# Cross attention: the maximum over tokens on TensorE, eight small products on ScalarE, two low parts earlier on VectorE

## The chip, the cores and the metric

The kernel runs on one core of a Trainium2 chip. Its engines run side by side, each with its own queue in program order, and wait for one another by semaphores: TensorE (PE; its weight loads are listed as PEld), VectorE (DVE), ScalarE (ACT), GpSimd (POOL) and SyncE (SP), which here issues the transfers. The metric is the device time of one launch, in microseconds (us).

## The reference, cut to what matters

Three layers follow one another, each added to its input: cross attention, self-attention, a mixture of 32 experts. Only the first is touched. For each of 16 batches, with c the normalized rows of x (128 tokens x 512) and q the context (2048 x 512):

```python
cq = einsum('bcd,bqd,d->bcq', c, q, w_cq) + b_cq
s = (c @ w_c + b_c)[:, :, None] + (q @ w_q + b_q)[:, None, :] + cq
a = softmax(s, axis=2)
c2q_att = einsum('bcq,bqd->bcd', a, q)
b_att = softmax(max(s, axis=2), axis=1)          # over the tokens
q2c_att = einsum('bc,bcd->bd', b_att, c)[:, None, :]
z = concatenate([c, c2q_att, c * c2q_att, c * q2c_att], -1) @ W_l.T + b_l
x = x + z
```

## The kernel before, in words

All products are made in three parts (`product`, lines 77 to 84): each float32 operand is split into a high part, rounded to a shorter format, and a low part, the rest; hi·hi, hi·lo and lo·hi are summed in PSUM. The high part is a copy on ScalarE (`high`, line 359 in the profile), the low part a subtraction on VectorE (`low`, line 490), in a few places on GpSimd (lines 328, 333).

Tokens lie on the 128 partitions. The context of a batch comes twice, 512 KB at a time, into four buffers `raw`: eight units "cols" (context transposed, for the scores) and eight units "rows" (for the weighted sum). Each unit is split into `ctx_hi` and `ctx_lo`, rings of eight slots that cols and rows share. A buffer of `raw` may be loaded again once VectorE has made the low part of what lay in it; a slot of the rings may be written again once TensorE has used it.

The work is a loop over batches, one step each, with an order written out by hand for each engine (`step` on PE, ACT, DVE, POOL and SP). A step of TensorE for batch b is: two transposes of probabilities (`turn_probs` 0 and 1), `project(0)` (c times its part of W), `gather(b, 0)` (weighted sum, first quarter: twelve products 512 wide), `sum_tokens` (five small products with the token weights `tok_exp`), `turn_probs(2)`, `gather(1)`, `turn_normed(b + 1)` (c of the next batch is transposed), `gather(2)`, `turn_probs(3)`, `project(3)` (c * q2c), `gather(3)`, then the four chunks of scores of batch b + 1 (`score`), with the transpose of c2q between the second and the third, and `project(1)` and `project(2)`.

What these wait for:

- `gather(g)` needs `probsT_lo` of quarter g: TensorE's transpose is copied by ScalarE (`probsT_high(g)`), then VectorE subtracts (`probsT_low(g)`, line 490, tile xa_probsT_lo).
- `turn_normed(b + 1)` needs `c` of the next batch: VectorE's `norm_moments`, two small operations on GpSimd (`inverse_spread`, lines 304 and 307), then VectorE's `norm` (line 514), which then also makes the dot product `row_dot` (line 516).
- `project(3)` needs c * q2c in its two parts: VectorE divides (`token_part`, lines 555 and 557) and makes four products of 128 x 128 (line 560), ScalarE the high part (`token_part_high`), GpSimd the low part (`token_part_low`, line 328).
- `score(b + 1, 0)` needs the weighted c of the next batch: ScalarE copies the transpose to `cT` (line 392), VectorE makes four products with a sum of 128 x 128 (`normed_weighted`, line 524), ScalarE the high part, VectorE the low part.
- `tok_exp` needs the largest of the 128 token maxima: GpSimd's `partition_all_reduce` (line 312), as soon as VectorE has `tok_max` (line 539); ScalarE makes the exponential right after those of the scores.
- `turn_probs(0)` needs the first exponentials (line 376), these the row maxima, these all four chunk maxima on VectorE; between the last chunk maxima stand low parts of rows, whose loads wait for buffers of `raw`.

On VectorE the step has, in this order: `probsT_low` 0 and 1, rows 6 and 7, sums, moments, `token_part`, `norm`, `probsT_low(2)`, cols 0 to 2 of the next batch, `normed_weighted`, cols 3, the low part of the weighted c, `probsT_low(3)`, cols 4 to 7, then maxima, rows and the parts of c2q.

## Time and profile before

| | us |
|---|---|
| median of three runs (1795.25 to 1806.26) | 1801.34 |
| the profiled execution's own time | 1805.52 |
| span of its trace | 1803.4 |
| TensorE busy, share of the span | 1547.5 (86%) |
| VectorE busy | 1184.1 (66%) |
| ScalarE busy | 890.0 (49%) |
| GpSimd busy | 522.3 (29%) |
| `partition_all_reduce`, 16 times | 18.5, mean 1.159 |
| `cq2c` products on VectorE (line 560), 64 times | 21.9 |
| `cw` products on VectorE (line 524), 64 times | 19.6 |

Cross attention fills the first 698 us of the span: the last result of VectorE (line 597) starts at 697.54. Busy time says how long an engine worked, not who set the time; for that, look at a step of TensorE and at what ended each of its idle times. In a row of order in time, the brackets at the end hold the idle time of that engine just before the row and what ended it.

### The profile page before, as it was taken

To read this page: it belongs to the slowest core of one execution; us is meant where nothing else is said; L and a number is where in the kernel's file an instruction comes from. 1 tells how busy PE (TensorE), PEld (TensorE's weight loads), DVE (VectorE), ACT (ScalarE), POOL (GpSimd) and SP (SyncE) were. 2 spreads that over 40 slices of the span, in tenths; PEclk is the share of its full clock that TensorE was granted. 3 is DMA by queue.
4 is the path that set the end of the run, shared out by engine and by line. 5 is a ranking of instruction groups with operands and counts; after the bars stand their busy time and mean duration, and the time that the engine had idled before them with its cause. 6 is when DMAs were issued, how large, how long until landed. Compare 5 with 4: busy or idle time off the path is not lost. (4 is left out here: it accounts for less than half of the span.)

```text
span 1803.4 us, 25504 instructions
## 1 busy us (share of the span) xinstructions
PE 1547.5 (86%) x7180; PEld 1243.6 (69%) x7180; DVE 1184.1 (66%) x1843; ACT 890.0 (49%) x1334; POOL 522.3 (29%) x470
## 2 busy tenths in 40 slices
PE   3899989999999994888997997998859999999765
PEld 2677777777777773676775776777648887787544
DVE  6888888878888872573274465546337777777654
ACT  5666665666666651451252243234116666666543
POOL 0111211111111112110430241051225666766333
PEclk9899999999999997877987996997879999999887
DMA  7766666666666653201001001000067999999776
GB/s 235 255 220 212 220 198 218 221 228 223 221 218 214 215 166 127 76 13 35 24 6 41 23 6 41 15 10 18 7 250 217 272 255 271 254 265 267 244 225 199
DMA packets 83325, 289.71 MB, mean 161 GB/s; under 512 B 14833, under 2 KB 15858, under 8 KB 76114
## 3 DMA queue, kind: packets, MB, share of 16 engines
q1 hardware_dynamic: 63282, 246.67, 40.1%
q0 software_dynamic: 20000, 42.55, 11.0%
q8 instruction: 18, 0.29, 0.1%
q14 instruction: 25, 0.20, 0.0%
HBM read 254.77 MB, written 34.41 MB: 160 GB/s over the span
## 5 line engine op out<-in xcount | busy, mean ns | idle before, releaser
L490 DVE TENSOR_TENSOR xa_ctx_lo<-xa_raw,xa_ctx_hi 128x1024 fp32r<-128x1024 f32 x256 | 320.7, 1279 | 52.9 <-ACT xa_ctx_hi L359 50.3
L359 ACT ACTIVATE xa_ctx_hi<-xa_raw 128x1024 fp32r<-128x1024 f32 x256 | 264.7, 1056 | 115.1 <-PE xa_summed L84 58.3
L1908 DVE TENSOR_TENSOR ex_w_lo<-ex_w_raw,ex_w_hi 128x1024 fp32r<-128x1024 f32 (+1 forms) x96 | 169.8, 1771 | 84.8 <-ACT ex_w_hi L1779 83.1
L82 PE MATMUL ex_up<-ex_w_hi,ex_xT_hi 128*128 128x512 f32 x320 | 139.9, 437 | 37.1 <-DVE ex_w_lo L1908 34.6
L1779 ACT ACTIVATE ex_w_hi<-ex_w_raw 128x1024 fp32r<-128x1024 f32 (+1 forms) x96 | 143.3, 1496 | 44.9 <-DMA ex_w_raw<-W_expert 44.9
L1728 POOL DMA_INDIRECT out<-ex_y,ex_near_pair x64 | 130.2, 2035 | 111.8 <-ACT ex_y L1813 56.9
L82 PE MATMUL xa_summed<-xa_ctx_hi,xa_probsT_hi 128*128 128x512 f32 x256 | 106.0, 414 | 47.1 <-DVE xa_probsT_lo L490 47.1
L83 PE MATMUL ex_up<-ex_w_lo,ex_xT_hi 128*128 128x512 f32 x320 | 131.9, 412 | 0.0
L84 PE MATMUL ex_up<-ex_w_hi,ex_xT_lo 128*128 128x512 f32 x320 | 131.9, 412 | 0.0
L312 POOL PARTITION_ALL_REDUCE xa_all_max<-xa_tok_max x16 | 18.5, 1159 | 361.6 <-DVE xa_tok_max L539 361.6
L82 PE MATMUL xa_scores<-xa_ctx_hi,xa_cw_hi 128*128 128x512 f32 x256 | 102.7, 401 | 7.6 <-DVE xa_cw_lo L490 7.6
L84 PE MATMUL xa_summed<-xa_ctx_hi,xa_probsT_lo 128*128 128x512 f32 x256 | 101.3, 396 | 0.0
L83 PE MATMUL xa_summed<-xa_ctx_lo,xa_probsT_hi 128*128 128x512 f32 x256 | 101.2, 395 | 0.0
L83 PE MATMUL xa_scores<-xa_ctx_lo,xa_cw_hi 128*128 128x512 f32 x256 | 100.9, 394 | 0.0
L84 PE MATMUL xa_scores<-xa_ctx_hi,xa_cw_lo 128*128 128x512 f32 x256 | 100.6, 393 | 0.0
L82 PEld LDWEIGHTS ex_up<-ex_w_hi,ex_xT_hi 128*128 128x128 f32 x320 | 63.6, 199 | 51.9 <-issue 40.2
L82 PEld LDWEIGHTS xa_summed<-xa_ctx_hi,xa_probsT_hi 128*128 128x128 f32 x256 | 49.0, 191 | 66.5 <-issue 51.1
L1179 DVE TENSOR_TENSOR sa_hT_lo<-sa_qkT,sa_hT_hi 32x512 fp32r<-32x512 f32 x32 | 34.6, 1083 | 90.4 <-ACT sa_hT_hi L1060 89.7
L1908 DVE TENSOR_TENSOR ex_xT_lo<-ex_turn,ex_xT_hi 128x512 fp32r<-128x512 f32 x81 | 55.6, 687 | 55.4 <-ACT ex_xT_hi L1779 55.3
L1005 POOL TENSOR_TENSOR sa_var_eps<-sa_mean_var,sa_eps_pow 128x1 f32<-128x1 f32 x32 | 6.1, 191 | 279.9 <-DVE sa_mean_var L1191 279.9
L1467 PE MATMUL sa_work<-sa_v,sa_probsT 128*128 128x33 f32 x512 | 75.2, 313 | 12.2 <-ACT sa_probsT L1060 12.2
L1467 PEld LDWEIGHTS sa_work<-sa_v,sa_probsT 128*128 128x128 f32 x512 | 73.1, 231 | 16.3 <-issue 12.5
(264 smaller groups left out, 4031.2 us busy)
## 6 DMA issues: line engine op xcount, KB each, us to landing
ex_w_raw<-W_expert SPq DMA_DIRECT2D x50, 1536.0 KB, 8.9
xa_raw<-ctx_cols SPq DMA_DIRECT2D x128, 512.0 KB, 4.7
xa_raw<-ctx_rows SPq DMA_DIRECT2D x128, 512.0 KB, 4.5
out<-sa_acc SPq DMA_DIRECT2D x18, 256.0 KB, 2.0
xa_x_in<-x SPq DMA_DIRECT2D x16, 256.0 KB, 5.0
xa_raw<-W_lT SPq DMA_DIRECT2D x8, 512.0 KB, 4.7
x_rows<-xa_x SPq DMA_DIRECT2D x16, 256.0 KB, 3.8
normed_rows<-sa_xn SPq DMA_DIRECT2D x16, 256.0 KB, 2.0
```

Source lines behind the costliest of these rows:

```text
L82: nc.tensor.matmul(out, sh, mh, start=first, stop=False)
L83: nc.tensor.matmul(out, sh, ml, start=False, stop=False)
L84: return nc.tensor.matmul(out, sl, mh, start=False, stop=last)
L312: nc.gpsimd.partition_all_reduce(all_max[:], tok_max[:], P, MAX_OVER_PARTITIONS).then_inc(all_max_done.sem, 1)
L359: return nc.scalar.activation(out, src, ACT.Copy)
L490: return V.tensor_tensor(out, raw, hi.bitcast(F32), ALU.subtract)
L1005: nc.gpsimd.tensor_tensor(var_eps[:], mean_var[:, 1:2], eps_pow[:, 0:1], ALU.add).then_inc(rstd_steps.sem, 1)
L1179: return V.tensor_tensor(out, raw, hi.bitcast(F32), ALU.subtract)
L1467: last = nc.tensor.matmul(work[h // 8][:, (h % 8) * VW:(h % 8 + 1) * VW], probsT[:, h, :], v[:, j, h, :], start=True, stop=True)
L1728: pool.indirect_dma_start(out, bass.IndirectOffsetOnAxis(ap=pairs, axis=0), y[:, u, :], None, compute_op=ALU.add).then_inc(added, 16)
L1779: return nc.scalar.activation(out, src, ACT.Copy)
L1908: return V.tensor_tensor(out, raw, hi.bitcast(F32), ALU.subtract)
```

## The change

It does three things, all in cross attention.

1. The maximum over the tokens: TensorE turns `tok_max` (a column of 128) into a row in PSUM after the first transpose of probabilities, VectorE takes the row's maximum after `probsT_low(0)`, and TensorE spreads it to all partitions by a product with ones after `project(0)`. ScalarE's `token_exp` moves behind the high parts of rows 6 and 7. GpSimd's reduction is gone.
2. The eight products of 128 x 128 of a step (`normed_weighted`, `token_part`) move from VectorE to ScalarE, each an activation with a scale, four of them also with a bias, read per partition.
3. On VectorE, `probsT_low(2)` now stands ahead of `norm`, and `probsT_low(3)` ahead of the low part of the weighted c and of cols 3. On ScalarE, cols 3 goes behind `probsT_high(3)`. On GpSimd, `inverse_spread` comes first, then `hold` (a copy of cT), then `x_plus_bias`.

VectorE, from the division by the token sum to the low part of cols 3. Before:

```order
L555 RECIPROCAL xa_tok_inv<-xa_scores 128x1
...
L557 TENSOR_SCALAR xa_q2c<-xa_scores,xa_tok_inv 128x4
...
L560 TENSOR_SCALAR xa_cq2c<-xa_cT,xa_q2c 128x128 x4
...
L514 TENSOR_SCALAR xa_c<-xa_x_in,xa_mean_var,xa_rstd 128x512
...
L516 ISA xa_cw,xa_row_dot<-xa_c,xa_w_c_rows 128x512
...
L490 TENSOR_TENSOR xa_probsT_lo<-xa_turn,xa_probsT_hi 128x512
...
L524 TENSOR_SCALAR xa_cw<-xa_cT,xa_w_cq_col,xa_w_q_col 128x128 x4
...
L490 TENSOR_TENSOR xa_ctx_lo<-xa_raw,xa_ctx_hi 128x1024
L490 TENSOR_TENSOR xa_cw_lo<-xa_cw,xa_cw_hi 128x512
L490 TENSOR_TENSOR xa_probsT_lo<-xa_turn,xa_probsT_hi 128x512
```

and now:

```order
L567 RECIPROCAL xa_tok_inv<-xa_scores 128x1
...
L569 TENSOR_SCALAR xa_q2c<-xa_scores,xa_tok_inv 128x4
...
L506 TENSOR_TENSOR xa_probsT_lo<-xa_turn,xa_probsT_hi 128x512
...
L530 TENSOR_SCALAR xa_c<-xa_x_in,xa_mean_var,xa_rstd 128x512
...
L532 ISA xa_cw,xa_row_dot<-xa_c,xa_w_c_rows 128x512
...
L506 TENSOR_TENSOR xa_ctx_lo<-xa_raw,xa_ctx_hi 128x1024
L506 TENSOR_TENSOR xa_probsT_lo<-xa_turn,xa_probsT_hi 128x512
L506 TENSOR_TENSOR xa_cw_lo<-xa_cw,xa_cw_hi 128x512
...
L506 TENSOR_TENSOR xa_ctx_lo<-xa_raw,xa_ctx_hi 128x1024
```

The first low part of probabilities (quarter 2) stood behind the four cq2c products, c and the dot product, and now stands ahead of c; the second (quarter 3) stood behind the four cw products, cols 3 and the low part of cw, and now follows cols 0 to 2 directly. Both groups of four products are gone here.

ScalarE, from the high part of c * q2c (in the change, from its four products) to the high part of quarter 3. Before:

```order
L359 ACTIVATE xa_cq2c_hi<-xa_cq2c 128x512
...
L359 ACTIVATE xa_ctx_hi<-xa_raw 128x1024
...
L392 ACTIVATE xa_cT<-xa_turn 128x512
L359 ACTIVATE xa_ctx_hi<-xa_raw 128x1024
...
L359 ACTIVATE xa_cT_hi<-xa_cT 128x512
...
L359 ACTIVATE xa_cw_hi<-xa_cw 128x512
...
L359 ACTIVATE xa_probsT_hi<-xa_turn 128x512
```

and now:

```order
L433 ACTIVATE xa_cq2c<-xa_cT,xa_q2c 128x128 x4
L358 ACTIVATE xa_cq2c_hi<-xa_cq2c 128x512
...
L358 ACTIVATE xa_ctx_hi<-xa_raw 128x1024
...
L391 ACTIVATE xa_cT<-xa_turn 128x512
...
L358 ACTIVATE xa_cT_hi<-xa_cT 128x512
...
L402 ACTIVATE xa_cw<-xa_cT,xa_w_q_col,xa_w_cq_col 128x128 x4
L358 ACTIVATE xa_cw_hi<-xa_cw 128x512
...
L358 ACTIVATE xa_probsT_hi<-xa_turn 128x512
L358 ACTIVATE xa_ctx_hi<-xa_raw 128x1024
```

The eight products stand here now, four ahead of cq2c_hi and four ahead of cw_hi; the high part of cols 3 (the second of the two ctx_hi rows before) has moved behind the high part of quarter 3.

The diff, with the declarations of semaphores and some wait lines left out:

```diff
+        all_max_ps = scores[:, 0, 16:17]
+        tok_max_row_ps = scores[0:1, 0, P:2 * P]
...
-            def token_maximum(b):
-                pool.wait_ge(tok_max_done.sem, tok_max_done.value(b, 1))
-                pool.nop(nofuse=True)
-                nc.gpsimd.partition_all_reduce(all_max[:], tok_max[:], P, MAX_OVER_PARTITIONS).then_inc(all_max_done.sem, 1)
...
             def hold(b):
                 pool.wait_ge(cT_done.sem, cT_done.value(b, 1))
+                pool.wait_ge(cc2q_done.sem, cc2q_done.value(b, 0))
                 pool.nop(nofuse=True)
                 nc.gpsimd.tensor_copy(cT_held[:], cT[:]).then_inc(held.sem, 1)
...
             def step(b, r, i, more):
-                token_maximum(b)
+                if more:
+                    inverse_spread(b + 1)
+                hold(b)
                 x_plus_bias(b, r, i)
-                hold(b)
-                if more:
-                    inverse_spread(b + 1)
                 token_part_low(b)
                 if more:
                     normed_low(b + 1)
...
             def token_exp(b):
                 act.wait_ge(all_max_done.sem, all_max_done.value(b, 1))
                 act.wait_ge(q2c_summed.sem, q2c_summed.value(b, 0))
-                nc.scalar.activation(tok_exp[:], all_max[:], ACT.Exp, bias=tok_max[:], scale=-1.0).then_inc(tok_exp_done.sem, 1)
+                nc.scalar.activation(tok_exp[:], all_max_ps, ACT.Exp, bias=tok_max[:], scale=-1.0).then_inc(tok_exp_done.sem, 1)
...
+            def normed_weighted(b):
+                act.wait_ge(cT_done.sem, cT_done.value(b, 1))
+                act.wait_ge(norm_steps.sem, norm_steps.value(b, 4))
+                for k in range(KD):
+                    nc.scalar.activation(cw[:, k * P:(k + 1) * P], cT[:, k * P:(k + 1) * P], ACT.Identity,
+                                         bias=w_q_col[:, k:k + 1], scale=w_cq_col[:, k:k + 1]).then_inc(cw_done.sem, 1)
...
+            def token_part(b):
+                act.wait_ge(q2c_steps.sem, q2c_steps.value(b, 2))
+                act.wait_ge(cc2q_lo_done.sem, cc2q_lo_done.value(b, 0))
+                for k in range(KD):
+                    nc.scalar.activation(cq2c[:, k * P:(k + 1) * P], cT[:, k * P:(k + 1) * P], ACT.Copy,
+                                         scale=q2c[:, k:k + 1]).then_inc(cq2c_done.sem, 1)
+
             def token_part_high(b):
-                act.wait_ge(q2c_steps.sem, q2c_steps.value(b, 2 + KD))
+                act.wait_ge(cq2c_done.sem, cq2c_done.value(b, KD))
                 act.wait_ge(z_done.sem, z_done.value(b, 0))
                 high(cq2c_hi[:], cq2c[:]).then_inc(cq2c_hi_done.sem, 1)
...
             exps(0)
-            token_exp(0)
...
                 probsT_high(b, 1)
                 rows_high(b, NU - 2)
                 rows_high(b, NU - 1)
+                token_exp(b)
                 if more:
                     cols_high(b + 1, 0)
                     cols_high(b + 1, 1)
                 probsT_high(b, 2)
+                token_part(b)
                 token_part_high(b)
                 if more:
                     cols_high(b + 1, 2)
                     normed_turned(b + 1)
-                    cols_high(b + 1, 3)
                     normed_high(b + 1)
+                    normed_weighted(b + 1)
                     normed_weighted_high(b + 1)
                 probsT_high(b, 3)
                 if more:
+                    cols_high(b + 1, 3)
                     cols_high(b + 1, 4)
                     cols_high(b + 1, 5)
                 weighted_out(b)
@@ -476,7 +493,6 @@
                     for h in range(3, NU - 2):
                         rows_high(b + 1, h)
                     exps(b + 1)
-                    token_exp(b + 1)
...
-            def normed_weighted(b):
-
-                dve.wait_ge(cT_done.sem, cT_done.value(b, 1))
-                dve.wait_ge(norm_steps.sem, norm_steps.value(b, 4))
-                for k in range(KD):
-                    V.tensor_scalar(cw[:, k * P:(k + 1) * P], cT[:, k * P:(k + 1) * P], w_cq_col[:, k:k + 1],
-                                    w_q_col[:, k:k + 1], ALU.mult, ALU.add).then_inc(cw_done.sem, 1)
...
+
+            def maximum_of_tokens(b):
+                dve.wait_ge(tok_max_turned.sem, tok_max_turned.value(b, 1))
+                V.reduce_max(max_row[:], tok_max_row_ps, AX.X).then_inc(max_row_done.sem, 1)
...
-            def token_part(b):
+            def token_mean(b):
 
                 dve.wait_ge(q2c_summed.sem, q2c_summed.value(b, 1))
                 V.reciprocal(tok_inv[:], tok_sum_ps).then_inc(q2c_steps.sem, 1)
                 dve.wait_ge(q2c_steps.sem, q2c_steps.value(b, 1))
                 V.tensor_scalar(q2c[:], q2c_ps, tok_inv[:], None, ALU.mult).then_inc(q2c_steps.sem, 1)
-                dve.wait_ge(q2c_steps.sem, q2c_steps.value(b, 2))
-                for k in range(KD):
-                    V.tensor_scalar(cq2c[:, k * P:(k + 1) * P], cT[:, k * P:(k + 1) * P], q2c[:, k:k + 1],
-                                    None, ALU.mult).then_inc(q2c_steps.sem, 1)
...
             def step(b, r, i, more):
                 probsT_low(b, 0)
+                maximum_of_tokens(b)
                 probsT_low(b, 1)
                 rows_low(b, NU - 2)
                 rows_low(b, NU - 1)
                 sums(b)
                 if more:
                     norm_moments(b + 1, 1 - r, i + r)
-                token_part(b)
+                token_mean(b)
+                probsT_low(b, 2)
                 if more:
                     norm(b + 1, 1 - r)
-                probsT_low(b, 2)
-                if more:
                     cols_low(b + 1, 0)
                     cols_low(b + 1, 1)
                     cols_low(b + 1, 2)
-                    normed_weighted(b + 1)
-                    cols_low(b + 1, 3)
+                probsT_low(b, 3)
+                if more:
                     normed_weighted_low(b + 1)
-                probsT_low(b, 3)
-                if more:
-                    for u in range(4, NU):
+                    for u in range(3, NU):
                         cols_low(b + 1, u)
...
+            def turn_token_maximum(b):
+                pe.wait_ge(tok_max_done.sem, tok_max_done.value(b, 1))
+                nc.tensor.transpose(tok_max_row_ps, tok_max[:], ident[:]).then_inc(tok_max_turned.sem, 1)
+
+            def spread_maximum(b):
+                pe.wait_ge(max_row_done.sem, max_row_done.value(b, 1))
+                nc.tensor.matmul(all_max_ps, ones[0:1, :], max_row[:], start=True, stop=True).then_inc(all_max_done.sem, 1)
...
             def step(b, more):
                 turn_probs(b, 0)
+                turn_token_maximum(b)
                 turn_probs(b, 1)
                 pe.wait_ge(x1_done.sem, x1_done.value(b, 0))
                 pe.wait_ge(cT_lo_done.sem, cT_lo_done.value(b, 1))
                 pe.wait_ge(weight_lo, KZ // NJ)
                 project(0, cT_hi, cT_lo, True, False).then_inc(c_projected.sem, 1)
+                spread_maximum(b)
                 gather(b, 0)
                 sum_tokens(b)
                 turn_probs(b, 2)
```

## Rows read from the trace of the kernel before

**Rows 1.** Fourteen steps: length; busy PE, PEld, DVE, ACT, POOL; clock; DMA; GB/s

```profile
90.37:664.32 573.95, 530.88 (x2494) 432.79 (x2493) 477.83 (x672) 352.46 (x504) 95.26 (x98) 1.00 0.66 217
```

**Rows 2.** Who waited for whom, same stretch: us in total, times, longest

```profile
PE xa_summed L82 <- DVE xa_probsT_lo L490: 39.6, 28, 1.6
PE xa_turn L655 <- DVE xa_c L514: 3.4, 4, 2.0
```

**Rows 3.** VectorE in order of time: start, length (us), instruction; step boundaries

```profile
90.37 0.27 DVE L539 TENSOR_SCALAR xa_tok_max<-xa_row_dot,xa_neg_max,xa_bias_sum 128x1 f32<-128x1 f32 x1
...
664.32 0.28 DVE L539 TENSOR_SCALAR xa_tok_max<-xa_row_dot,xa_neg_max,xa_bias_sum 128x1 f32<-128x1 f32 x1
```

**Rows 4.** TensorE in order of time, one step (in brackets: idle before, its end)

```profile
338.02 1.11 PE L682 MATMUL xa_turn<-xa_ident,xa_probs 128*128 128x128 f32 x8
...
344.85 1.03 PE L710 MATMUL xa_scores<-xa_tok_exp,xa_c 128*128 128x1 f32 x8
...
345.74 0.70 PE L682 MATMUL xa_turn<-xa_ident,xa_probs 128*128 128x128 f32 x4
...
349.01 0.60 PE L655 MATMUL xa_turn<-xa_ident,xa_c 128*128 128x128 f32 x4
...
350.81 0.49 PE L82 MATMUL xa_summed<-xa_ctx_hi,xa_probsT_hi 128*128 128x512 f32 x1 [1.20 <-DVE xa_probsT_lo L490]
...
358.67 0.49 PE L82 MATMUL xa_summed<-xa_ctx_hi,xa_probsT_hi 128*128 128x512 f32 x1 [1.59 <-DVE xa_probsT_lo L490]
```

**Rows 5.** VectorE in order of time, the same step and the end of the last

```profile
325.80 2.35 DVE L490 TENSOR_TENSOR xa_ctx_lo<-xa_raw,xa_ctx_hi 128x1024 fp32r<-128x1024 f32 x2
...
346.38 1.04 DVE L560 TENSOR_SCALAR xa_cq2c<-xa_cT,xa_q2c 128x128 f32<-128x128 f32 x4
347.71 0.55 DVE L514 TENSOR_SCALAR xa_c<-xa_x_in,xa_mean_var,xa_rstd 128x512 f32<-128x512 f32 x1 [0.29 <-POOL xa_rstd L307]
348.29 1.77 DVE L516 CUSTOM_DVE_ANT_0 xa_cw<-xa_c,xa_w_c_rows 128x512 f32<-128x512 f32 x1
...
350.00 0.68 DVE L490 TENSOR_TENSOR xa_probsT_lo<-xa_turn,xa_probsT_hi 128x512 fp32r<-128x512 f32 x1
350.60 4.57 DVE L490 TENSOR_TENSOR xa_ctx_lo<-xa_raw,xa_ctx_hi 128x1024 fp32r<-128x1024 f32 x3
355.09 1.10 DVE L524 TENSOR_SCALAR xa_cw<-xa_cT,xa_w_cq_col,xa_w_q_col 128x128 f32<-128x128 f32 x4
...
357.86 0.68 DVE L490 TENSOR_TENSOR xa_probsT_lo<-xa_turn,xa_probsT_hi 128x512 fp32r<-128x512 f32 x1
```

**Rows 6.** ScalarE in order of time, the same step and the end of the last

```profile
332.46 2.23 ACT L359 ACTIVATE xa_ctx_hi<-xa_raw 128x1024 fp32r<-128x1024 f32 x2 [1.49 <-DMA xa_raw<-ctx_rows]
335.61 0.69 ACT L376 ACTIVATE xa_probs<-xa_scores,xa_neg_max 128x512 f32<-128x512 f32 x1 [0.92 <-DVE xa_neg_max L537]
...
344.91 2.01 ACT L359 ACTIVATE xa_ctx_hi<-xa_raw 128x1024 fp32r<-128x1024 f32 x2 [3.16 <-PE xa_summed L84]
346.82 0.58 ACT L359 ACTIVATE xa_probsT_hi<-xa_turn 128x512 fp32r<-128x512 f32 x1
...
356.23 0.63 ACT L359 ACTIVATE xa_cw_hi<-xa_cw 128x512 fp32r<-128x512 f32 x1 [4.01 <-DVE xa_cw L524]
```

**Rows 7.** GpSimd in order of time, the same step

```profile
344.92 1.27 POOL L318 TENSOR_TENSOR xa_x_bias<-xa_x_in,xa_b_l_rows 128x512 f32<-128x512 f32 x1 [7.66 <-DVE xa_mean_var L509]
...
348.23 1.29 POOL L328 TENSOR_TENSOR xa_cq2c_lo<-xa_cq2c,xa_cq2c_hi 128x512 fp32r<-128x512 f32 x1 [0.55 <-ACT xa_cq2c_hi L359]
```

**Rows 8.** VectorE in order of time, a later step

```profile
509.16 2.29 DVE L560 TENSOR_SCALAR xa_cq2c<-xa_cT,xa_q2c 128x128 f32<-128x128 f32 x4
```

**Rows 9.** GpSimd in order of time, that later step

```profile
509.46 1.34 POOL L318 TENSOR_TENSOR xa_x_bias<-xa_x_in,xa_b_l_rows 128x512 f32<-128x512 f32 x1 [9.02 <-issue]
```

**Rows 10.** ScalarE by line and shape: busy us, mean ns, idle before

```profile
L407 ACT ACTIVATE xa_c2q<-xa_summed,xa_row_inv 128x512 f32<-128x512 f32 x16 | 11.0, 688 | 38.1 <-PE xa_summed L84 38.1
L1060 ACT ACTIVATE sa_wg_hi<-sa_wg_raw 128x128 fp32r<-128x128 f32 x1 | 0.3, 309 | 17.1 <-DMA sa_wg_raw<-W_g 17.1
```

More of the change, by code:

```diff
@@ L24 @@
 U32 = mybir.dt.uint32
-MAX_OVER_PARTITIONS = bass.bass_isa.ReduceOp.max
 P = 128
```

14 lines of the change are left out of this document (9 added, 5 removed).

## Prediction

> **What bounds the kernel now.** I read the busy times of cross attention first, then the waits, then one step engine by engine. In fourteen whole steps, between the token maxima at 90.37 and 664.32 [rows 3], 573.95 us passed, 41.0 a step, and TensorE was busy for 530.88 of them at a granted clock of 1.00, the level of 2.4 GHz [rows 1]. VectorE and ScalarE were busy for 477.83 and 352.46. So TensorE sets the pace, and its idle time, 573.95 - 530.88 = 43.07 or 3.07 a step, is what a reordering can win here. The waits say where it lies: 39.6 us in 28 waits of `gather` for low parts of probabilities, two in each step, and 3.4 us in four waits of `turn_normed` for c [rows 2]. These make 43.0: nothing else holds TensorE. In the step that I follow, `gather(2)` came 1.20 late and `gather(3)` 1.59 late [rows 4].
>
> Why they are late stands on VectorE [rows 5]. The low part for `gather(2)` started at 350.00, behind four cq2c products (1.04), c (0.55) and the dot product (1.77), though ScalarE had its high part by 346.82 + 0.58 = 347.40 [rows 6]. The low part for `gather(3)` started at 357.86, behind cols 0 to 2 (4.57), the cw products (1.10), cols 3 and the low part of cw; its high part was late too, since ScalarE had stood still for 4.01 us until VectorE's cw was there [rows 6].
>
> **The change, part by part.** I move the rows of this step to the new order; times are those of the trace before.
>
> *The maximum.* TensorE gains a transpose and a one-column product in a queue that has no idle time there, so a gain is excluded. Four transposes took 0.60, or 0.15 each; the four products of `sum_tokens` took 345.74 - 344.85 = 0.89, or 0.22 each [rows 4]. I take 0.4 a step; the ends are 0.25 and, if each costs as much as a whole group of four transposes, 1.2. The Trainium skill, page VectorE: DVE Perf Modes, section Rules for kernel authors, says to reduce along partitions on GpSimd, which speaks against this part. The sum goes by the rows above.
>
> The new wait, `spread_maximum` for VectorE's row maximum, holds `gather(0)` behind it, but is met. ScalarE was idle for 3.16 us before 344.91, hence done with its two copies and rows 6 and 7 (about 2.01 for two units) by 341.75, and with the copies by 339.7 [rows 6]. VectorE then needs 0.68 for its low part and at most 0.55 (c, four times as wide) for the maximum: 341.0 at the latest. `project(0)` starts at 338.02 + 1.11 and lasts 2.8 (from 345.74 to 349.01 lie four transposes and twelve such products), so it ends at 341.9. `token_exp` falls into ScalarE's idle 3.16 us, before its reader at 344.85 + 0.4. GpSimd's reduction was under other work; leaving it out wins nothing by itself.
>
> *The first low part.* With `gather(0)` 0.4 later, ScalarE's high part is there at 347.8, the low part at 348.5. `gather(2)` arrives at 350.81 - 1.20 + 0.4 = 350.0, so its wait goes, with 1.5 to spare. What is late next is c, now behind this low part: 348.5 + 0.55 = 349.05. It no longer waits for GpSimd, where `inverse_spread` stood behind `x_plus_bias` (1.27) [rows 7] and now stands first; `hold` and `x_plus_bias` end some 0.8 later, and their readers are at the end of the step. `turn_normed` arrives at 349.01 + 0.4 = 349.4, so 0.35 is left.
>
> *The second low part.* From the end of c (348.26) to that of cols 2 (355.17) VectorE took 6.9, of which 0.6 was the first low part [rows 5]. So cols 2 now ends at 349.05 + 6.3 = 355.35. ScalarE's high part must be there by then. Its new products lie between 0.309 (128 x 128, no pointer) and 0.688 (128 x 512, with a scale by pointer) [rows 10]. The pointer is worth 0.688 - 0.58 = 0.11, the price of the same width without one [rows 6]. I take 0.42 for cq2c and 0.53 for cw (two pointers), near the lower end, since the width is that of its row: 1.7 and 2.1 for four. From 347.8: cq2c 1.7, its high part 0.63, cols 2 1.0, cT and its high part 1.2, cw 2.1, its high part 0.63, then the high part of quarter 3, 0.58: 355.6. The low part ends at 356.3. `gather(3)` arrives at 358.67 - 1.59 - 1.20 + 0.4 = 356.3. So this wait goes too, with nothing to spare. `project(3)`, 2.8 earlier at 353.5, needs GpSimd's low part: 350.1 + 1.29 = 351.4, in time. By the Trainium skill, page ScalarE: Activation LUTs, section What ACT_TABLE_LOAD costs, a 128-wide activation with one pointer takes 0.39, with two 0.48, and neighbours overlap by 0.09; by that, the eight would take 2.9 instead of 3.8, and no run here shows it yet.
>
> *What binds next.* Taken alone this makes 3.07 - 0.4 = 2.67 a step. But the exponentials have their own chain. The first ended at 335.61 + 0.69 = 336.3, and `turn_probs(0)` took it at 338.02: 1.7 of slack. They hang on rows 4, for whose transfer ScalarE waited 1.49 until 332.46 [rows 6]; that load goes out when the low part of rows 0 is done (about 326.97, first of two at 325.80 [rows 5]), hence some 5.5 earlier. Rows 0 comes behind cols 7, and cols 7 is loaded into the buffer that the low part of cols 3 frees. That low part ended at 355.09 + 1.10 + 1.14 = 357.3; now it follows the quarter's low part and that of cw: 356.3 + 0.6 + 1.14 = 358.0, 0.7 later. With 5.0 to 5.5 for the load and 1.0 for its high part, cols 7 is ready at 364.0 to 364.5, about as before. So the exponentials come hardly earlier, 0.2 to 0.6 by my reckoning, while TensorE would come 2.67 earlier with 1.7 of slack: a wait of 0.4 to 0.8 takes the place of part of what was won. I take 0.55.
>
> **Sum.** 3.07 - 0.4 - 0.55 = 2.1 a step; 14 x 2.1 = 29.4. The two steps outside that stretch I count at +1 and -0.4. So 30 us less than the profiled execution's 1805.5, or 1775.5; that execution was 4.2 above the median of the runs, 1801.34, from which I forecast 1771. About 1% (18 us) is what a measurement of this kernel can tell from no change.
>
> **The rivals.**
>
> 1. *The loads don't bind.* If they land sooner or the low parts of cols come sooner, 2.67 a step or, with 0.25 for TensorE's additions, 2.8 remains: 14 x 2.8 + 1 = 40, or 1761. For it: VectorE loses eight products that took 2.1 in this step. Chance 0.15.
>
> 2. *The products on ScalarE are dear.* At 0.688 each the eight take 5.5 instead of 3.8. The high part of quarter 3 comes 1.7 later, and `gather(3)` waits 1.7: 2.1 - 1.7 = 0.4 a step, and 1.2 at half that excess: 6 to 17 us, 1785 to 1795. Against it: the width in rows 10. The Trainium skill, page ScalarE: Activation LUTs, section Rules for kernel authors, tells to do multiplications and additions on VectorE, not here; it speaks for this rival. Chance 0.17.
>
> 3. *c takes the place of the low part.* c now hangs on ScalarE's two units of cols ahead of the high part; 2.4 later there, and `turn_normed` waits 2.1, which leaves nothing: 1801. Four steps with a wait for c [rows 2] speak for it, the 0.35 to spare too; against it, those waits came with four cq2c products of 2.29 beside GpSimd's `x_plus_bias` [rows 8, 9] against 1.04 [rows 5], and these products have left VectorE. Chance 0.10.
>
> 4. *Slower: GpSimd holds VectorE up ahead of cols 3.* Rows 8 and 9 show the price: a GpSimd instruction of 1.34 made VectorE's products 1.25 longer. The dot product's 1.77 lies beside another one of 1.29 [rows 5, 7]. The order of both engines is new, and ahead of cols 3 nothing is spare: what falls there passes through load and rows to the exponentials undiminished. Three such blocks more are 3.75 a step against 2.1 won, 1.65 x 14 = 23 us slower, 1824. It decides from 3.4 us (2.1 + 1.3) on, with cols 3 done later than 361.4. The Trainium skill, page SBUF — State Buffer, section Who interferes with whom, calls the ports that the two share an exclusive lock, and the rows just named agree. Against it: two of the blocks are paid in the 6.3 already. Chance 0.08.
>
> That the order of the engines changes as the diff says is seen in the order itself, so that is no rival.
>
> **Chances and range.** The forecast, 1764 to 1782, has 0.50. Faster by over 1% (below 1783): 0.50, 0.15 of the first rival and a third of the second, 0.70. Within 1%: 0.22. Slower: 0.08. The range 1757 to 1792 leaves out the dearest end of rival 2 and rivals 3 and 4 above, and little below.
>
> **What would show it.** In the profile after: the 39.6 us of waits for low parts nearly gone; in their place waits of `turn_probs` for the exponentials of about half a us a step; ScalarE's 128 x 128 products at 0.4 to 0.55; its idle 4.01 before cw_hi gone; TensorE's two additions at 0.4; a step of 38.9. What would make me wrong: waits for c (rival 3), `gather(3)` still waiting for a high part (rival 2), longer cols on VectorE beside GpSimd (rival 4), or no wait for exponentials at all (rival 1).

## The result, and the profile after

The changed kernel takes 1776.24 us (median of 4 runs, 1771.99 to 1784.03) against 1803.8 of the kernel before (4 runs, 1795.25 to 1810.47): 0.985 of it, with a 95% interval of 0.9814 to 0.9885. The forecast was 1771, the range 1757 to 1792. The profiled execution after is the median one, 1776.24, with a span of 1774.4.

The fourteen whole steps now lie between the token maxima at 89.81 and 638.31. Stretch and busy times there, columns as in [rows 1]:

```profile
89.81:638.31 548.50, 538.96 (x2536) 434.07 (x2535) 447.11 (x574) 390.76 (x616) 98.39 (x85) 1.00 0.68 227
```

A step takes 548.50 / 14 = 39.18 instead of 41.0. TensorE is idle for 548.50 - 538.96 = 9.54, or 0.68 a step instead of 3.08. The waits of TensorE in that stretch, as in [rows 2]:

```profile
PE xa_turn L687 <- ACT xa_probs L375: 6.1, 14, 0.4
PE xa_projected L81 <- DVE xa_c2qT_lo L506: 2.8, 5, 0.7
```

No wait for a low part of probabilities is left, and none for c. The exponentials are waited for in each step, as forecast. The waits for `c2qT_lo`, late in a step, were not forecast. Fourteen steps give back 14 x (41.00 - 39.18) = 25.5 of the 29.3 between the two profiled executions (1805.5 and 1776.2).

One step in order of time, TensorE first, as in [rows 4]:

```profile
325.05 0.74 PE L687 MATMUL xa_turn<-xa_ident,xa_probs 128*128 128x128 f32 x4 [0.44 <-ACT xa_probs L375]
325.63 0.27 PE L693 MATMUL xa_scores<-xa_ident,xa_tok_max 128*1 128x128 f32 x1
325.74 0.65 PE L687 MATMUL xa_turn<-xa_ident,xa_probs 128*128 128x128 f32 x4
...
329.20 0.38 PE L697 MATMUL xa_scores<-xa_max_row,xa_ones 1*128 1x1 f32 x2
329.50 0.50 PE L81 MATMUL xa_summed<-xa_ctx_hi,xa_probsT_hi 128*128 128x512 f32 x1
```

The wait for the exponentials is the 0.44 at 325.05. The new transpose (L693) moved the next instruction by 0.11, the new product (L697) by 0.30. VectorE, as in [rows 5]:

```profile
335.06 0.69 DVE L506 TENSOR_TENSOR xa_probsT_lo<-xa_turn,xa_probsT_hi 128x512 fp32r<-128x512 f32 x1 [1.08 <-ACT xa_probsT_hi L358]
335.67 0.54 DVE L530 TENSOR_SCALAR xa_c<-xa_x_in,xa_mean_var,xa_rstd 128x512 f32<-128x512 f32 x1
336.24 0.69 DVE L532 CUSTOM_DVE_ANT_0 xa_cw<-xa_c,xa_w_c_rows 128x512 f32<-128x512 f32 x1
...
336.86 5.70 DVE L506 TENSOR_TENSOR xa_ctx_lo<-xa_raw,xa_ctx_hi 128x1024 fp32r<-128x1024 f32 x3
342.48 0.68 DVE L506 TENSOR_TENSOR xa_probsT_lo<-xa_turn,xa_probsT_hi 128x512 fp32r<-128x512 f32 x1
...
343.68 3.48 DVE L506 TENSOR_TENSOR xa_ctx_lo<-xa_raw,xa_ctx_hi 128x1024 fp32r<-128x1024 f32 x3
```

ScalarE, as in [rows 6]:

```profile
334.93 1.27 ACT L433 ACTIVATE xa_cq2c<-xa_cT,xa_q2c 128x128 f32<-128x128 f32 x4
...
339.04 1.64 ACT L402 ACTIVATE xa_cw<-xa_cT,xa_w_q_col,xa_w_cq_col 128x128 f32<-128x128 f32 x4
```

GpSimd, as in [rows 7], with the two subtractions that now run beside cols 0 to 2:

```profile
337.00 2.23 POOL L328 TENSOR_TENSOR xa_cq2c_lo<-xa_cq2c,xa_cq2c_hi 128x512 fp32r<-128x512 f32 x1 [1.71 <-ACT xa_cq2c_hi L358]
339.28 2.20 POOL L333 TENSOR_TENSOR xa_cT_lo<-xa_cT,xa_cT_hi 128x512 fp32r<-128x512 f32 x1
```

The dot product takes 0.69 instead of 1.77, ScalarE's four products 1.27 and 1.64. But cols 0 to 2 take 5.70 instead of 4.57, while GpSimd's two subtractions, 2.23 and 2.20, lie beside them; cols 3 to 5 (343.68), with nothing of GpSimd beside them, take 3.48.

### The profile page after: what moved, and what is told of

It is laid out like the page before. It is cut to its first block and busy times, and to the rows that moved or that the text cites. A ratio compares the mean times of both kernels' runs of the same rounds, so it can differ in the third digit from the quotient of the medians.

```text
span 1774.4 us, 25544 instructions
## 1 busy us (share of the span) xinstructions
PE 1553.0 (88%) x7228; PEld 1240.6 (70%) x7228; DVE 1150.6 (65%) x1731; ACT 933.9 (53%) x1462; POOL 526.7 (30%) x454
## 5 line engine op out<-in xcount | busy, mean ns | idle before, releaser
L506 DVE TENSOR_TENSOR xa_ctx_lo<-xa_raw,xa_ctx_hi 128x1024 fp32r<-128x1024 f32 x256 | 338.7, 1349 | 59.5 <-ACT xa_ctx_hi L358 58.8
L1923 DVE TENSOR_TENSOR ex_w_lo<-ex_w_raw,ex_w_hi 128x1024 fp32r<-128x1024 f32 (+1 forms) x96 | 169.8, 1771 | 83.3 <-ACT ex_w_hi L1794 82.0
L1743 POOL DMA_INDIRECT out<-ex_y,ex_near_pair x64 | 138.7, 2167 | 110.9 <-ACT ex_y L1828 52.1
L1482 PE MATMUL sa_work<-sa_v,sa_probsT 128*128 128x33 f32 x512 | 70.5, 302 | 12.2 <-ACT sa_probsT L1075 12.2
L1482 PEld LDWEIGHTS sa_work<-sa_v,sa_probsT 128*128 128x128 f32 x512 | 68.5, 219 | 16.4 <-issue 12.5
L1740 POOL DMA_INDIRECT ex_xg<-normed_rows,ex_near_pair x64 | 72.1, 1126 | 21.2 <-issue 19.2
```

The source lines that it names most:

```text
L506: return V.tensor_tensor(out, raw, hi.bitcast(F32), ALU.subtract)
L1482: last = nc.tensor.matmul(work[h // 8][:, (h % 8) * VW:(h % 8 + 1) * VW], probsT[:, h, :], v[:, j, h, :], start=True, stop=True)
L1740: pool.indirect_dma_start(xg[:, u, :], None, normed, bass.IndirectOffsetOnAxis(ap=pairs, axis=0)).then_inc(gathered[u], 16)
L1743: pool.indirect_dma_start(out, bass.IndirectOffsetOnAxis(ap=pairs, axis=0), y[:, u, :], None, compute_op=ALU.add).then_inc(added, 16)
L1923: return V.tensor_tensor(out, raw, hi.bitcast(F32), ALU.subtract)
```

## The experiments

The change has three parts: the maximum on TensorE, the products on ScalarE, and the order (low parts sooner, `cols_high` 3 later on ScalarE, GpSimd's work rearranged). The table has all eight ways to switch them on or off. Each kernel was timed against the one before on its chip (medians of before: 1802.8 to 1805.6); us is the median, the step the mean of the fourteen steps of its profiled execution, the waits TensorE's idle time in such a step. In every kernel with any of the edits `token_exp` stands where the change has it (behind the high parts of rows 6 and 7), so the rows differ from "before" by that as well. Small differences are read from the step: the layers behind cross attention, the same code in all kernels, took 1097 to 1109 us in the fourteen profiled executions.

| kernel | maximum | products | order | us | ratio to before | step | waits |
|---|---|---|---|---|---|---|---|
| before | – | – | – | 1803.8 | 1 | 41.00 | 3.08 |
| e5 | yes | – | – | 1803.55 | 0.9988 (0.9960 to 1.0015) | 40.83 | 1.78 |
| e9 | – | yes | – | 1792.05 | 0.9939 (0.9916 to 0.9961) | 40.28 | 2.20 |
| e10 | – | – | yes | 1827.28 | 1.0133 (1.0100 to 1.0166) | 42.57 | 3.58 |
| e3 | yes | yes | – | 1767.59 | 0.9791 (0.9759 to 0.9823) | 38.52 | 0.58 |
| e1 | yes | – | yes | 1823.02 | 1.0096 (1.0069 to 1.0123) | 42.22 | 2.94 |
| e2 | – | yes | yes | 1788.07 | 0.9907 (0.9879 to 0.9935) | 39.95 | 1.85 |
| the change | yes | yes | yes | 1776.24 | 0.9850 (0.9814 to 0.9885) | 39.18 | 0.68 |

### e1 to e3: one part undone

`e1_products_back` (products on VectorE):

```
-            def token_part(b):                      # ScalarE
-                    nc.scalar.activation(cq2c[...], cT[...], ACT.Copy, scale=q2c[:, k:k + 1])...
+            def token_part(b):                      # VectorE, behind probsT_low(b, 2)
+                    V.tensor_scalar(cq2c[...], cT[...], q2c[:, k:k + 1], None, ALU.mult)...
...
+                    cols_low(b + 1, 2)
+                    normed_weighted(b + 1)
                 probsT_low(b, 3)
```

Expected: 

> The change, but with the eight 128 x 128 products of a step back on VectorE (the four of cq2c behind the first low part, the four of cw behind cols 2). Step after the change: 39.18 us. Theory (VectorE's row of work ahead of the second low part and of cols 3 sets the step, through the load of cols 7, rows 0 and rows 4 to the exponentials): the products put 2.1 to 3.4 us back into it; c comes late for its transpose by 0.7 to 1.9, the second low part and the exponentials by about 2; a step of 41.0 to 41.8, 25 to 38 us slower than the change, about the time of the kernel before. Rival (the new order of the two low parts did it alone): a step within 0.3 of 39.18, within 5 us of the change.

It took 47 us more than the change. The waits of TensorE:

```profile
PE xa_summed L81 <- DVE xa_probsT_lo L488: 35.7, 14, 2.6
PE xa_turn L658 <- DVE xa_c L512: 4.5, 14, 0.3
```

`gather(3)` waits 2.55 in each step. The direction is the theory's, the path is not: the exponentials, which it had about 2 late, are waited for in three steps only (1.0 us in all), and c comes 0.3 late instead of 0.7 to 1.9. Beside 2.26 more of idle time in a step there are 0.78 more of busy time for the same instructions (549.94 against 538.96 in fourteen steps); that lies in the clock, as e5 will show.

`e2_max_back` (the reduction back on GpSimd, first in its step; products and order as in the change):

```
+                token_maximum(b)                    # GpSimd, first in the step
-                maximum_of_tokens(b)                # VectorE
-                turn_token_maximum(b)               # TensorE
-                spread_maximum(b)
```

Expected: 

> The change, but with the token maximum back on GpSimd (its reduction first in GpSimd's step; token_exp stays where the change has it). Theory: TensorE's transpose and one-column product cost 0.4 to 0.5 us a step and lie inside the loop that sets the step, so it goes to 38.7, with the wait for the exponentials still about 0.4; 5 to 8 us faster than the change. Rival (GpSimd's reduction was in the way, and leaving it out paid for TensorE's two): a step of 39.2 or more, no gain.

It took 11.8 us more than the change: the theory, which was the prediction's, fell. A step became 0.77 longer although TensorE had less to do (busy for 533.43 in fourteen steps). A wait is back in it:

```profile
PE xa_summed L82 <- DVE xa_probsT_lo L509: 14.4, 14, 1.3
```

`e3_order_back` (the old order; products on ScalarE, maximum on TensorE):

```
-                probsT_low(b, 2)                    # VectorE
                 if more:
                     norm(b + 1, 1 - r)
+                probsT_low(b, 2)
...
+                    cols_low(b + 1, 3)
+                    normed_weighted_low(b + 1)
                 probsT_low(b, 3)
```

Expected: 

> The change, but with the old order: on VectorE the low part of quarter 2 behind norm, that of quarter 3 behind cols 3 and the low part of cw; on ScalarE cols 3 ahead of cT_hi; on GpSimd x_plus_bias and hold ahead of inverse_spread. Theory: gather(3) waits again, 1 to 1.8 us, gather(2) at most 0.3, c some tenths; the wait for the exponentials goes, since cols 3 comes earlier; a step of 39.8 to 40.6, 8 to 18 us slower than the change. Rival (moving the products did it alone): a step within 0.3 of 39.18.

It fell too: 1767.59, 8.7 us less than the change. One wait of TensorE is left, and the exponentials are in time:

```profile
PE xa_summed L81 <- DVE xa_probsT_lo L506: 8.1, 14, 0.6
```

That is 0.58 in each step: with the other two parts in place, the old order already has the low part for quarter 2 in time, and what it loses on quarter 3 is less than what the new one loses on the exponentials and `c2qT_lo`. The idle times alone don't say how much less:

```profile
90.09:629.35 539.26, 531.15 (x2533) 434.93 (x2532) 444.92 (x574) 391.01 (x617) 86.99 (x84) 1.00 0.68 231
```

Of the 0.66 by which a step is shorter than the change's, 0.10 is idle time; the rest is TensorE's busy time for the same instructions (531.15 against 538.96), which no run here takes apart.

### e9, e10, e5: one part alone

`e9_products_only` and `e10_order_only` are the kernel before with the edits of the change for that part alone.

Expected of e9: 

> The kernel before with the eight small products on ScalarE alone; the maximum stays on GpSimd, the order of the low parts is the old one. Theory (the reduction still keeps GpSimd until some 9 us after the token maximum, so c comes as late as before; VectorE has 2.1 less to do ahead of the low part for the third quarter): the wait of gather(2) stays at 0.9 to 1.3, that of gather(3) falls from 1.6 to 0.3 to 0.7, a step 39.7 to 40.3 and the whole 10 to 18 us faster than before. Rival (products without the other parts win nothing, as the maximum alone): gather(3) still waits 1.3 or more, within 6 us of before. Second rival (the products are the whole gain): both waits under 0.6, 1767 to 1775.

The time came out as the theory had it (10.7 us faster), but not by its waits: both of `gather` stay, at 0.2 to 1.7, and seven steps wait for c. GpSimd and VectorE in one step:

```profile
329.12 1.16 POOL L313 PARTITION_ALL_REDUCE xa_all_max<-xa_tok_max  x1 [21.34 <-DVE xa_tok_max L550]
338.26 1.27 POOL L319 TENSOR_TENSOR xa_x_bias<-xa_x_in,xa_b_l_rows 128x512 f32<-128x512 f32 x1 [7.99 <-DVE xa_mean_var L528]
...
340.39 0.59 POOL L308 TENSOR_TENSOR xa_rstd<-xa_var_eps,xa_eps_pow 128x1 f32<-128x1 f32 x1
```

```profile
341.02 0.55 DVE L533 TENSOR_SCALAR xa_c<-xa_x_in,xa_mean_var,xa_rstd 128x512 f32<-128x512 f32 x1 [1.47 <-POOL xa_rstd L308]
```

GpSimd's next instruction after the reduction starts 9.1 us after the reduction's start, and VectorE then stands still for 1.47, waiting for `rstd`.

Expected of e10: 

> The kernel before with the new order alone (low part for quarter 2 ahead of c, that for quarter 3 ahead of the columns of unit 3, GpSimd's work in the new order); products on VectorE, the maximum on GpSimd. Theory (the order only trades one wait for another): the wait of gather(2) vanishes, that of gather(3) is 2.3 or more and waits for c appear in most steps; after so long a wait the granted clock falls to 0.5 in several steps; 8 to 28 us slower than before. Rival (the prediction's: low parts sooner remove TensorE's waits): both waits together under 2, 5 to 15 us faster than before.

It went as the theory says, 24.5 us slower. TensorE's waits:

```profile
PE xa_summed L82 <- DVE xa_probsT_lo L491: 35.8, 14, 2.6
PE xa_turn L656 <- DVE xa_c L515: 12.9, 14, 1.8
```

`gather(2)` no longer waits, as the prediction argued, but the second low part comes 2.6 late and c up to 1.8: the order alone moves the lateness on.

`e5_max_only` is the kernel before with the maximum's edit alone.

Expected: 

> The kernel before with one part of the change alone: the token maximum by a transpose and a product on TensorE and a maximum on VectorE; all products stay on VectorE, the order of the low parts and of GpSimd's work is the old one. Theory (the reduction keeps GpSimd for about 9 us of a step though its record shows 1.16, and VectorE's shared work with it): GpSimd's x_plus_bias comes right after x1 instead of 6 us later, the four waits for c vanish, the products of cq2c take about 1.04 each in all steps, the wait of the third gather stays at about 1.5, TensorE gets 0.5 more to do; a step 40.2 to 40.5 and the whole 7 to 12 us faster than before. Rival (the reduction lay beside other work and its removal wins nothing): TensorE's addition alone counts, a step 41.4, about 6 us slower than before.

The mechanism is the theory's, the time lies between the two: 0.9988 (0.996 to 1.0015). The waits for c and for `gather(2)` are gone, but `gather(3)` waits 1.78 in each step, and behind that wait the clock falls. One such place on TensorE, and stretches of the same trace (a step without a fall, the fall, a step with one):

```profile
318.61 0.49 PE L81 MATMUL xa_summed<-xa_ctx_hi,xa_probsT_hi 128*128 128x512 f32 x1 [1.79 <-DVE xa_probsT_lo L487]
...
319.69 0.63 PE L82 MATMUL xa_summed<-xa_ctx_lo,xa_probsT_hi 128*128 128x512 f32 x1
320.12 0.63 PE L83 MATMUL xa_summed<-xa_ctx_hi,xa_probsT_lo 128*128 128x512 f32 x1
```

```profile
256.27:296.47 40.20, 38.40 (x185) 31.45 (x184) 33.12 (x49) 25.21 (x36) 5.87 (x6) 1.00 0.68 220
319.50:323.00 3.50, 3.50 (x10) 2.72 (x9) 1.25 (x2) 0.00 (x0) 0.00 (x0) 0.51 0.87 205
296.47:337.45 40.98, 39.19 (x181) 31.93 (x180) 32.91 (x50) 25.21 (x37) 5.86 (x6) 0.96 0.67 219
```

From 319.5 the granted clock is 0.51, the lower of the two levels (1.2 GHz), and a product follows the last one after 0.43 instead of 0.23. Ten of the fourteen steps have such a fall; they take 41.25 on the mean, the other four 39.78. The wait is 1.78 to 1.80 in all fourteen, so its length alone does not decide. e10 has eleven falls, e1 ten and e9 two; the change has none. The kernel before has one, and that stands not behind its waits of up to 1.65 for low parts but behind its longest wait, for c:

```profile
513.93 1.11 PE L655 MATMUL xa_turn<-xa_ident,xa_c 128*128 128x128 f32 x4 [1.98 <-DVE xa_c L514]
```

```profile
513.90:517.40 3.50, 3.24 (x9) 2.46 (x10) 3.50 (x6) 2.06 (x3) 0.12 (x1) 0.51 0.00 0
```

The wait has its cause on ScalarE:

```profile
357.65 0.63 ACT L357 ACTIVATE xa_cw_hi<-xa_cw 128x512 fp32r<-128x512 f32 x1 [2.76 <-DVE xa_cw L521]
358.19 0.58 ACT L357 ACTIVATE xa_probsT_hi<-xa_turn 128x512 fp32r<-128x512 f32 x1
```

The high part for quarter 3 (358.19) stands behind that of cw, and this waits 2.76 for VectorE's cw products, which stand behind cols 0 to 2.

### e7 and e8: what the reduction occupies

Both are the change with a reduction whose result nobody reads:

```
+            def idle_reduction():
+                nc.gpsimd.partition_all_reduce(idle_max[:], eps_pow[:, 0:1], P, MAX_OVER_PARTITIONS)
...
             def step(b, r, i, more):
+                pool.wait_ge(tok_max_done.sem, tok_max_done.value(b, 1))     # e7: first in the step
+                idle_reduction()
...
                     normed_low(b + 1)
+                    idle_reduction()                                         # e8: last, instead
```

Expected of e7: 

> The change with one more instruction: a maximum over partitions on GpSimd as before's, of constants and with an output that nobody reads, first in GpSimd's part of a step, behind the token maximum of VectorE. Theory (the reduction occupies GpSimd itself for far longer than its record): GpSimd's next instruction starts 8 to 9.5 us after the reduction's start, x_plus_bias and the low parts of cq2c and cT are pushed back, a step 40.2 to 40.8 and the whole 14 to 22 us slower than the change. Rival (what the reduction cost came through the engines that waited for its result): a step within 0.3 of the change's 39.18.

```profile
331.99 1.16 POOL L316 PARTITION_ALL_REDUCE xa_idle_max<-xa_eps_pow  x1 [22.86 <-DVE xa_tok_max L555]
341.35 0.18 POOL L310 TENSOR_TENSOR xa_var_eps<-xa_mean_var,xa_eps_pow 128x1 f32<-128x1 f32 x1 [8.20 <-issue]
```

```profile
339.62 0.18 DVE L533 BATCH_NORM_AGGREGATE xa_mean_var<-xa_stats 128x2 f32<-128x6 f32 x1
```

The record of the reduction is 1.16 long; the next instruction starts 9.36 after its start, and 1.55 after `mean_var`, the last thing that it needed, was done (339.62 + 0.18). A step takes 40.02, a little under the range, the kernel 1790.69, 14.4 us more than the change: the theory holds for the time lost. But it isn't every instruction that comes late. In the last batch, where no `inverse_spread` follows, the copy `hold` comes next:

```profile
652.40 1.16 POOL L316 PARTITION_ALL_REDUCE xa_idle_max<-xa_eps_pow  x1 [23.47 <-DVE xa_tok_max L555]
653.45 0.67 POOL L328 COPY xa_cT_held<-xa_cT 128x512 f32<-128x512 f32 x1
661.20 1.27 POOL L322 TENSOR_TENSOR xa_x_bias<-xa_x_in,xa_b_l_rows 128x512 f32<-128x512 f32 x1 [7.08 <-issue]
```

It starts 1.05 after the reduction's start, and the addition behind it 8.80 after; e2 and e10 show the same in their last batch. So the reduction itself need not be at work for 9 us; what holds the first addition behind it stays open.

Expected of e8: 

> The change with the same unused maximum over partitions, now last in GpSimd's part of a step, where GpSimd has nothing to do for some 20 us. Theory (the reduction occupies GpSimd and nothing else): it lies in GpSimd's idle time, a step 39.0 to 39.35, the whole within 2 us of the change. Rival (while it runs it holds up VectorE, ScalarE or the loads): a step more than 0.4 longer, the whole over 6 us slower.

```profile
351.56 0.38 POOL L316 PARTITION_ALL_REDUCE xa_idle_max<-xa_eps_pow  x1 [6.20 <-issue]
```

Here 6.20 of idle time lie ahead of a record of 0.38; what lies behind it can't be seen, since GpSimd's next instruction waits for the next batch. The step, 39.37, is just over the expectation's 39.35, and the median, 1781.81, 5.6 us over the change where at most 2 were expected, with intervals that overlap (0.9852 to 0.9924 against 0.9814 to 0.9885). The same instruction costs more where GpSimd has work behind it; whether the place at the end is quite free stays open.

### e4, e6, e11, e12: what still waits

`e4_cols3_first` is the change with one line moved, and `e6_cols3_cT_later` has, besides, a wait on GpSimd ahead of its second subtraction, that for cT:

```
                 probsT_low(b, 3)
                 if more:
+                    cols_low(b + 1, 3)              # VectorE; e4 and e6
                     normed_weighted_low(b + 1)
...
                 if more:
+                    pool.wait_ge(lo_done.sem, lo_done.value(b + 1, NU - 2))     # GpSimd; e6
                     normed_low(b + 1)
```

Expected of e4: 

> The change, with one swap on VectorE: cols 3 ahead of the low part of cw. Theory (the exponentials are late because the buffer for cols 7 comes free 0.6 too late): low part of cols 3 done 0.6 earlier, ScalarE's wait for cols 7 shorter by 0.4 to 0.6, the wait of turn_probs for the exponentials from 0.44 to under 0.1, a step of 38.6 to 38.8, 5 to 8 us faster than the change. Rival (the transfers as a whole are at their rate, so earlier issue doesn't bring them sooner): step and wait unchanged within 0.1.

1767.43, 8.8 us less than the change; the exponentials are waited for in six steps instead of fourteen. So that wait does hang on the low part of cols 3, for the greater part: 0.17 a step is left where under 0.1 was expected. The waits for `c2qT_lo` are gone as well.

Expected of e6: 

> The change with two things moved: the low part of the columns of unit 3 ahead of that of cw, as in e4_cols3_first, and GpSimd's two subtractions (the low parts of cq2c and cT) held until VectorE has made the low parts of the columns of units 0 to 5. Theory (the three subtractions of cols 0 to 2 take 5.7 us because GpSimd's run beside them): these three take about 4.6, all waits of TensorE in a step are under 0.1, a step 38.2 to 38.5, 1 to 4 us faster than e4 (1763 to 1766). Rival (TensorE's own work is already all that counts in e4): within 1 us of e4.

The expectation speaks of two subtractions; the edit holds only the second, and the first (cq2c) still lies beside cols 0 to 2. The three low parts in e4, then the three and GpSimd's two in e6:

```profile
334.50 5.70 DVE L506 TENSOR_TENSOR xa_ctx_lo<-xa_raw,xa_ctx_hi 128x1024 fp32r<-128x1024 f32 x3
```

```profile
328.44 4.59 DVE L507 TENSOR_TENSOR xa_ctx_lo<-xa_raw,xa_ctx_hi 128x1024 fp32r<-128x1024 f32 x3
```

```profile
328.58 2.23 POOL L328 TENSOR_TENSOR xa_cq2c_lo<-xa_cq2c,xa_cq2c_hi 128x512 fp32r<-128x512 f32 x1 [1.92 <-ACT xa_cq2c_hi L359]
339.12 1.31 POOL L333 TENSOR_TENSOR xa_cT_lo<-xa_cT,xa_cT_hi 128x512 fp32r<-128x512 f32 x1 [8.31 <-DVE xa_ctx_lo L507]
```

So the three take 5.70 with two subtractions of GpSimd beside them, 4.59 with one and, as cols 3 to 5 of the change show, 3.48 with none: each costs VectorE 1.1. A subtraction of GpSimd takes 2.2 beside them and 1.31 alone. The fourteen steps of e6:

```profile
87.54:620.66 533.12, 531.86 (x2541) 437.30 (x2540) 442.18 (x575) 391.34 (x617) 85.83 (x85) 1.00 0.71 234
```

TensorE is idle for 1.3 us in 533, a step takes 38.08 (e4 38.43), and 1761.58 (0.9774, 0.9732 to 0.9815) is the least of all kernels run, 14.7 us under the change and 5.9 under e4, whose interval (0.9758 to 0.9824) overlaps. The mechanism is the theory's, with one subtraction instead of two; that e6 is the faster of the two kernels is not settled.

`e11_max_low3_first` keeps the products on VectorE and takes the wait of e5 away (the edit against e5):

```
                     normed_high(b + 1)              # ScalarE
-                    normed_weighted_high(b + 1)
                 probsT_high(b, 3)
                 if more:
+                    normed_weighted_high(b + 1)
...
                     cols_low(b + 1, 2)              # VectorE
+                probsT_low(b, 3)
+                if more:
                     normed_weighted(b + 1)
                     cols_low(b + 1, 3)
                     normed_weighted_low(b + 1)
-                probsT_low(b, 3)
-                if more:
```

Expected: 

> e5_max_only with two things moved: ScalarE's high part for quarter 3 ahead of that of cw, and VectorE's low part for quarter 3 ahead of the cw products and the columns of unit 3. Products stay on VectorE. Theory (in e5 the wait of 1.78 for this low part costs itself and, behind it, 1.1 us of half-speed clock in 10 of 14 steps): the wait is under 0.3, the clock stays at 1.0 in 12 or more of the 14 steps, a step 38.8 to 39.5 and the whole 22 to 34 us faster than e5. Rival (the clock falls for another reason): the wait goes and the clock still falls in 6 steps or more, a step over 39.6.

1765.06 (0.9799, 0.9763 to 0.9835): 38.5 us less than e5 by two moved calls, more than expected; not one of the fourteen steps has a fall of the clock. The waits in its fourteen steps:

```profile
PE xa_turn L684 <- ACT xa_probs L374: 5.3, 13, 0.4
PE xa_projected L81 <- DVE xa_c2qT_lo L487: 0.9, 3, 0.4
```

A step went from 40.83 to 38.54. Of these 2.29 us, 1.31 are idle time (1.78 - 0.47); the rest, 0.97, is busy time (546.60 against 533.06 in fourteen steps) and fits the clock (10 x 1.47 / 14 = 1.05).

`e12_max_cols3_low3` puts cols 3 ahead of that low part (the edit against e11):

```
                     cols_low(b + 1, 2)
+                    cols_low(b + 1, 3)
                 probsT_low(b, 3)
                 if more:
                     normed_weighted(b + 1)
-                    cols_low(b + 1, 3)
```

Expected: 

> e11_max_low3_first with one thing moved: the low part of the columns of unit 3 ahead of the low part for quarter 3 on VectorE (in e11 it stood behind that and the cw products, and VectorE waited 0.66 ahead of it); products on VectorE. Theory (the wait for the exponentials, 0.4 in a step of e11, hangs on the load into the buffer that this low part frees): cols 3 comes 2.4 earlier, that wait goes in most steps, gather(3) still doesn't wait (its low part comes 0.5 later with 1.2 to spare), a step 37.9 to 38.2, 3 to 7 us faster than e11: 1758 to 1762, level with the fastest so far (e6). Rival (the exponentials hang on something else): the wait stays at 0.4, within 2 us of e11's 1765.

```profile
PE xa_summed L81 <- DVE xa_probsT_lo L487: 3.9, 14, 0.3
PE xa_turn L684 <- ACT xa_probs L374: 1.4, 5, 0.4
```

```profile
336.57 6.21 DVE L487 TENSOR_TENSOR xa_ctx_lo<-xa_raw,xa_ctx_hi 128x1024 fp32r<-128x1024 f32 x4
342.70 0.68 DVE L487 TENSOR_TENSOR xa_probsT_lo<-xa_turn,xa_probsT_hi 128x512 fp32r<-128x512 f32 x1
```

The exponentials are in time in nine steps, as the theory says, but cols 0 to 3 take 6.21 beside GpSimd's work, the low part starts at 342.70, and `gather(3)` waits 0.28 in each step: one wait for another, a step of 38.63 against 38.54. The 7.5 us between the medians (intervals 0.98 to 0.9849 and 0.9763 to 0.9835) are more than these steps account for (1.2). In the two profiled executions, 8.0 apart, 6.4 lie behind cross attention (1096.9 in e11, 1103.3 in e12), where the code is the same, so they don't tell the two kernels apart.

## Why the prediction was right, point by point

- **What bounds.** Right: of 3.08 us of idle time a step 0.68 are left, and the gain is theirs, less what TensorE has to do in addition.
- **TensorE's additions, 0.4.** Right: 0.11 and 0.30.
- **"GpSimd's reduction was under other work; leaving it out wins nothing by itself."** This step failed. In [rows 7] `x_plus_bias` starts at 344.92, though the last of its two conditions in the code, VectorE's sum x for the batch before, was met at 339.0; the row names `mean_var`, for which `x_plus_bias` doesn't wait. That sum, and the reduction of that step, before:

```profile
338.31 0.69 DVE L597 TENSOR_TENSOR xa_x<-xa_projected,xa_x_bias 128x512 f32<-128x512 f32 x1 [1.30 <-PE xa_projected L84]
```

```profile
336.09 1.16 POOL L312 PARTITION_ALL_REDUCE xa_all_max<-xa_tok_max  x1 [22.57 <-DVE xa_tok_max L539]
```

  From the reduction's start to the next instruction 8.83 passed; e9 shows 9.14, e7 9.36. With nothing but the maximum moved (e5), the waits for c and for the low part for quarter 2 are gone: c needs GpSimd's `rstd` (0.29 of waiting in the step of [rows 5]), and GpSimd's late subtraction lay beside the dot product, 1.77 long there and 0.69 in e5, ahead of that low part. With the products on ScalarE the maximum's part is worth 12 us in the new order (e2) and 24.5 in the old one (e9 against e3); alone it gave nothing (e5), since the next wait was longer and brought the low clock.
- **The first low part, c with 0.35 to spare.** Right: c is ready at 335.67 + 0.54 = 336.21 and its transpose starts at 336.64, 0.43 later. But the waits for c that rival 3 named do appear in e2, e7, e9 and e10, where a reduction stands ahead of GpSimd's other work (and, 0.3 long, in e1, where the cq2c products stand ahead of c): the room for c came in good part from the step that was priced at nothing.
- **ScalarE's products, 1.7 and 2.1 for four.** Priced too high: they took 1.27 and 1.64, 390 and 479 ns each on the mean. From the figures of the Trainium skill, page ScalarE: Activation LUTs, section What ACT_TABLE_LOAD costs, 0.39 and 0.48 with an overlap of 0.09 come out as an estimate; the trace agrees, in the sum as well (2.9 for the eight).
- **The second low part, with nothing to spare.** Right: it is done at 342.48 + 0.68 = 343.16, and `gather(3)` starts at 343.29. From the end of c to that of cols 2 VectorE took 6.35 (336.21 to 342.56), where 6.3 was forecast. Cols 0 to 2 took 5.70 instead of 4.57, but the dot product ahead of them 0.69 instead of 1.77: GpSimd's two subtractions changed their place and not their price, so rival 4's further blocks did not come. ScalarE's high part was there 0.7 before VectorE could use it (341.83), by its cheaper products; the prediction had ScalarE the later of the two by 0.25.
- **The exponentials, 0.55 a step.** Right: 0.44, in every step, and e4 bears out the cause that was named: with the low part of cols 3 sooner, six steps of fourteen still have such a wait.
- **The source of the gain.** The text gave it to the low parts that come sooner. The table says otherwise: this order costs 24.5 us alone, 19.5 beside the maximum and 8.7 beside both; beside the products alone it may win 4 (the intervals overlap). The maximum and the products together give 37, ten more than the change. So the number was right partly by luck: all that TensorE waited for was counted as won, whichever part would win it, and the part that was given the credit took some of it away. The Trainium skill, page VectorE: DVE Perf Modes, section Rules for kernel authors, sends a reduction along partitions to GpSimd. Where GpSimd has work behind the reduction, e2 and e7 show what that costs here, 11.8 and 14.4 us. The Trainium skill, page ScalarE: Activation LUTs, section Rules for kernel authors, gives multiplications and additions to VectorE. In the change's order that costs 47 us (e1), while in e11 VectorE keeps the products at no loss, once the low part goes ahead of those of cw.
- **Sum.** 2.1 a step forecast, 1.82 measured. Of the difference, 0.13 is idle time (0.68 instead of 0.55: 0.2 for `c2qT_lo`, less what the exponentials fell short), and 0.18 is busy time, which grew by 0.58 a step (from 530.88 to 538.96 in fourteen) instead of 0.4. The two steps outside were to add 0.6 us; outside the fourteen steps 3.8 came (29.3 - 25.5), 2.4 of them in the last batch (its last sum x starts 33.2 after the last token maximum before, 30.8 in the change). That the two shortfalls and this surplus nearly meet is luck again.

## What to carry to other kernels

Where an instruction of an engine starts late and nothing that it waits for in the code is late, an instruction ahead of it on that engine may cost more than its record; look for that before it is called hidden. When waits of TensorE are moved, price the longest one that is left and not the sum alone: one of 1.8 us cost, with the clock behind it, about as much as two of 1.2 and 1.6. Parts of a change that feed one chain can be worth more together than the sum of what each is worth alone (here 37 us against 0 and 11), or take something away, so they are tested in combinations.
